# A graph-attention and hypergraph block: attention weights from the masked sum over the neighbours instead of from scores

### What is the reference?

```python
# layer 0 (x: [64,128,256], adj: [64,128,128], mask: [64,128])
q, k = jnp.split(X @ Wqk, 2, axis=-1)
v = X @ Wv
agg = jnp.einsum('bij,bjd->bid', adj, k * mask[:, :, None])
w = inv_scale * mask * jnp.einsum('bid,bid->bi', q, agg)
L = jax.nn.softmax(w, axis=1)[:, :, None] * v
x = _layernorm(x + L)
# layer 1, H = (adj != 0): hypergraph_conv(x, W1) -> relu -> layer_norm -> hypergraph_conv(., W2)
# with out = Dn * H @ (Be * H^T @ (x @ W^T)) + b
x = _layernorm(x + y + x)      # y is the output of the second convolution
```

### What was edited?

The weights are computed as w_i = sum_d T_id (sum_j (adj mask)_ij x_jd). T is now laid out by rows (node on the partition, 24 products of 256 columns in place of 12 of 512). The masked sum over the neighbours is a product of its own, `agg_product`, in split fp32r from the third group on, in plain fp32 for the first two. GpSimd masks the transposed adjacency by a column per group (`at_m`) and makes its low part and that of x; ScalarE makes the two high parts. VectorE's dots run over 256 columns instead of 128. The loads of adj and of the broadcast mask rows are gone. In TensorE's order, half of the V product and the transpose of p move ahead of W1 blocks 2 and 3, and the c2 product moves behind W1 block 1; `final_sum` moves behind the softmax scale on VectorE. The low part of W2 loses its two extra columns (258 to 256), some spacers are added in SBUF, the z product signals by halves, and the last step and the last group have another order of small work and stores, which the cut diff shows in part.

```diff
+        w2_hi, w2_lo = sb("w2_hi", [P, HC, W2ROW], F32R), sb("w2_lo", [P, HC, D], F32R)
+        sb("spacer_x", [P, 16])
 
         x_in = sb("x_in", [P, 2, GR, D])
         xt_in = sb("xt_in", [P, 2, DC, GN])
         at_in = sb("at_in", [P, 2, GR, N])
-        a_in = sb("a_in", [P, 2, GR, N])
-        mask_in = sb("mask_in", [P, 2, GR, N])
+        mcol = sb("mcol", [P, NG, GR])
+        at_m = sb("at_m", [P, GR, N])
+        at_hi, at_lo = sb("at_hi", [P, GR, N], F32R), sb("at_lo", [P, GR, N], F32R)
+        x_hi, x_lo = sb("x_hi", [P, GR, D], F32R), sb("x_lo", [P, GR, D], F32R)
         xt_hi, xt_lo = sb("xt_hi", [P, DC, GN], F32R), sb("xt_lo", [P, DC, GN], F32R)
-        tt = sb("tt", [P, DC, GN])
-        am = sb("am", [P, GR, N])
-        dot_junk = sb("dot_junk", [P, GR, N])
...
@@ -110,6 +114,7 @@
         hve = sb("hve", [P, GR])
         rs = sb("rs", [P, GR])
         u0 = sb("u0", [P, GR, W2N])
+        sb("spacer_u", [P, 24])
...
-        ps_t = ps[:, 0:2, :]
+        ps_agg = ps[:, 2:4, :].rearrange("p a (b d) -> p (a b) d", d=D)
         ps_v = ps[:, 0:2, :].rearrange("p a (b d) -> p (a b) d", d=D)
-        ps_s = ps[:, 2, :].rearrange("p (g n) -> p g n", g=GR)
         ps_w = ps[0:GR, 2, 0:N]
...
@@ -172,9 +177,8 @@
         x_loaded = [sem("x_loaded_even"), sem("x_loaded_odd")]
         xt_loaded = [sem("xt_loaded_even"), sem("xt_loaded_odd")]
         at_loaded = [sem("at_loaded_even"), sem("at_loaded_odd")]
-        am_loaded = [sem("am_loaded_even"), sem("am_loaded_odd")]
...
 
             def load_over(old, m):
 
                 sp.wait_ge(s["rr_ready"], old.n + 1)
                 sp.wait_ge(s["cnt_ready"], (old.n + 1) * GR)
+                sp.wait_ge(s["at_m_ready"], old.n + 1)
                 load_at(m)
-                sp.wait_ge(s["am_ready"], old.n + 1)
-                load_am(m)
                 sp.wait_ge(s["r1_ready"], (old.n + 1) * GR)
                 load_x(m)
 
...
-            def split_product(o, w, m, first, last):
+            def split_product(o, w, m, first, last, low=None):
 
                 for j, (a, b) in enumerate(((1, 0), (0, 1), (0, 0))):
-                    mm = nc.tensor.matmul(o, w[a], m[b], start=first and j == 0, stop=last and j == 2)
+                    mm = nc.tensor.matmul(o if low is None or b == 0 else low, w[a], m[b], start=first and j == 0,
+                                          stop=last and j == 2)
                 return mm
...
                 pe.wait_ge(s["xt_lo_ready"], n.n + 1)
                 wait(pe, s["r1_ready"], n.n * GR)
-                for c in range(DC):
-                    if n.n == 0:
-                        pe.wait_ge(s["m_lo_ready"], c + 1)
-                    for co in range(DC):
-                        mm = split_product(ps_t[:, co, :],
-                                           (m_hi[:, c, co * P:(co + 1) * P], m_lo[:, c, co * P:(co + 1) * P]),
-                                           (xt[0][:, c, :], xt[1][:, c, :]), c == 0, c == DC - 1)
-                mm.then_inc(s["t_done"], 1)
-
-            def s_product(n, o):
-                pe.wait_ge(s["tt_ready"], n.n + 1)
-                wait(pe, s["gp_ready"], n.n)
                 for k in range(GR):
                     for c in range(DC):
-                        mm = nc.tensor.matmul(o[:, k, :], tt[:, c, k * N:(k + 1) * N],
-                                              xt_in[:, n.par, c, k * N:(k + 1) * N], start=c == 0, stop=c == DC - 1)
-                mm.then_inc(s["s_done"], 1)
+                        if n.n == 0 and k == 0:
+                            pe.wait_ge(s["m_lo_ready"], c + 1)
+                        mm = split_product(ps_v[:, k, :], (xt[0][:, c, k * N:(k + 1) * N], xt[1][:, c, k * N:(k + 1) * N]),
+                                           (m_hi[:, c, :], m_lo[:, c, :]), c == 0, c == DC - 1)
+                mm.then_inc(s["t_done"], 1)
+
+            def agg_product(n, o):
+
+                wait(pe, s["gp_ready"], n.n)
+                if n.n < SPLIT_FROM:
+                    pe.wait_ge(s["at_m_ready"], n.n + 1)
+                    pe.wait_ge(x_loaded[n.par], 16 * (n.half + 1))
+                    for k in range(GR):
+                        mm = nc.tensor.matmul(o[:, k, :], at_m[:, k, :], x_in[:, n.par, k, :], start=True, stop=True)
+                else:
+                    pe.wait_ge(s["at_lo_ready"], n.n + 1 - SPLIT_FROM)
+                    for k in range(GR):
+                        pe.wait_ge(s["x_lo_ready"], (n.n - SPLIT_FROM) * GR + k + 1)
+                        mm = split_product(o[:, k, :], (at_hi[:, k, :], at_lo[:, k, :]),
+                                           (x_hi[:, k, :], x_lo[:, k, :]), True, True)
+                mm.then_inc(s["agg_done"], 1)
 
...
             def v_product(n, ks=ALL, xt=xt_parts):
+                if ks[0] == 0:
+                    pe.wait_ge(s["tt_ready"], n.n + 1)
                 for k in ks:
                     for c in range(DC):
...
-            def z_product(g):
+            def z_product(g, o=ps_zt):
 
                 pe.wait_ge(s["gp_ready"], g.n + 1)
-                wait(pe, s["u0_ready"], g.n * GR)
-                for k in range(GR):
-                    pe.wait_ge(s["x1_ready"], g.n * GR + k + 1)
-                    for c in range(DC):
-                        mm = nc.tensor.matmul(ps_zt[:, c, k * N:(k + 1) * N], x1[:, g.par, k, c * P:(c + 1) * P],
+                if g.n < NG - 1:
+                    wait(pe, s["u0_ready"], g.n * GR)
+                for c in range(DC):
+                    for k in range(GR):
+                        if c == 0:
+                            pe.wait_ge(s["x1_ready"], g.n * GR + k + 1)
+                        mm = nc.tensor.matmul(o[:, c, k * N:(k + 1) * N], x1[:, g.par, k, c * P:(c + 1) * P],
                                               gp[:, g.par, k, :], start=True, stop=True)
-                mm.then_inc(s["z_done"], 1)
+                    mm.then_inc(s["z_done"], 1)
 
             def w1_product(g, hcs):
                 for hc in hcs:
-                    if hc == 2:
+                    if hc == 2 and g.n < NG - 1:
                         wait(pe, s["f_ready"], g.n * GR)
...
-            def w2_product(g, k):
+            def w2_product(g, k, split=False):
                 if k >= 2:
                     pe.wait_ge(s["u0_ready"], g.n * GR + k - 1)
                 for hc in range(HC):
+                    if split and hc == HC - 1:
+                        q_transposes(g, ps_q)
                     if k == 0:
                         pe.wait_ge(s["h_lo_ready"], g.n * HC + hc + 1)
                     mm = split_product(ps[:, W2_BANK[k], 0:W2N],
                                        (h_hi[:, hc, k * N:(k + 1) * N], h_lo[:, hc, k * N:(k + 1) * N]),
-                                       (w2_hi[:, hc, :], w2_lo[:, hc, :]), hc == 0, hc == HC - 1)
+                                       (w2_hi[:, hc, 0:W2N], w2_lo[:, hc, :]), hc == 0, hc == HC - 1,
+                                       ps[:, W2_BANK[k], 0:D])
                 mm.then_inc(s["w2_done"], 1)
...
-            def step(g, n, last, early=()):
+            def step(g, n, last, end=False):
                 t_product(n)
                 z_product(g)
-                s_product(n, ps_s)
+                agg_product(n, ps_agg)
                 w1_product(g, (0,))
                 w_transpose(n)
+                w1_product(g, (1,))
                 if last:
                     c2_split_product(last)
-                w1_product(g, (1,))
                 g_product(n)
-                if early:
-                    v_product(n, early)
-                    p_transpose(n)
+                v_product(n, HALVES[0])
+                p_transpose(n)
                 w1_product(g, (2, 3))
-                if not early:
-                    p_transpose(n)
-                v_product(n, ALL[len(early):])
+                v_product(n, HALVES[1])
                 if not last:
                     pe.wait_ge(s["w2_lo_ready"], 1)
                 for k in range(3):
                     w2_product(g, k)
-                q_transposes(g, ps_q)
-                w2_product(g, 3)
+                if not end:
+                    q_transposes(g, ps_q)
+                w2_product(g, 3, end)
...
@@ -500,12 +508,22 @@
 
             def t_copy(n):
                 act.wait_ge(s["t_done"], n.n + 1)
-                nc.scalar.copy(tt[:], ps_t).then_inc(s["tt_ready"], 1)
-
-            def zt_high(g):
-                act.wait_ge(s["z_done"], g.n + 1)
+                nc.scalar.copy(tt[:], ps_v).then_inc(s["tt_ready"], 1)
+
+            def at_high(m):
+                act.wait_ge(s["at_m_ready"], m.n + 1)
+                act.wait_ge(s["agg_done"], m.n)
+                nc.scalar.copy(at_hi[:], at_m[:]).then_inc(s["at_hi_ready"], 1)
+
+            def x_high(m):
+                act.wait_ge(x_loaded[m.par], 16 * (m.half + 1))
+                act.wait_ge(s["agg_done"], m.n)
```

(129 more changed lines are left out.)

59 lines of the change are left out of this document (29 added, 30 removed).

### What does the profiler show before the change?

The page is one execution under the profiler, slowest core; times in us unless marked ns, Lnnn a source line. Parts: engine busy times, 40 slices in busy tenths (PEclk is TensorE's granted clock), DMA queues, the critical chain, the costliest instruction groups (busy, mean ns, idle before and its releaser), DMA issues. The chain is left out here.

```text
span 406.6 us, 8038 instructions
## 1 busy us (share of the span) xinstructions
PE 394.6 (97%) x2696; PEld 357.6 (88%) x2696; DVE 336.5 (83%) x1098; ACT 283.5 (70%) x499; POOL 218.0 (54%) x200
## 2 busy tenths in 40 slices
PE   7999999999999999999999999999999999999893
PEld 6889989999898999989899998989999898999681
DVE  3477898897979889798988979798897979887875
ACT  3549575868859586885958678595868859584672
POOL 1835456565555656555565655556565555644122
PEclk9999999999999999999999999999999999999999
DMA  8821407140441615044161513416160441411102
GB/s 258 307 74 42 167 3 207 54 171 37 96 165 54 206 54 184 24 110 151 54 206 55 164 44 93 168 54 206 54 183 25 97 164 54 155 54 27 52 1 104
DMA packets 19489, 44.50 MB, mean 109 GB/s; under 512 B 4340, under 2 KB 4468, under 8 KB 19444
## 3 DMA queue, kind: packets, MB, share of 16 engines
q1 hardware_dynamic: 19016, 43.20, 32.4%
q10 hardware_dynamic: 432, 0.79, 0.5%
HBM read 35.56 MB, written 8.42 MB: 108 GB/s over the span
## 5 line engine op out<-in xcount | busy, mean ns | idle before, releaser
L271 PE MATMUL ps<-w_hi,h_lo 128*128 128x258 f32 x256 | 74.0, 289 | 0.0
L271 PE MATMUL ps<-w_hi,h_hi 128*128 128x258 f32 x256 | 73.0, 285 | 0.0
L271 PE MATMUL ps<-w_lo,h_hi 128*128 128x258 f32 x256 | 72.3, 282 | 0.0
L999 POOL TENSOR_TENSOR q<-sq 128x512 f32<-128x512 f32 x31 | 43.2, 1395 | 41.2 <-ACT sq L520 41.2
L271 PE MATMUL ps<-zt_hi,w_lo 128*128 128x512 f32 x128 | 53.6, 419 | 0.0
L513 ACT ACTIVATE h<-ps,vec_cols 128x512 f32<-128x512 f32 x64 | 43.8, 685 | 13.1 <-PE ps L271 11.4
L988 POOL TENSOR_TENSOR u_lo<-u,u_hi 128x512 fp32r<-128x512 f32 x28 | 36.2, 1291 | 29.4 <-ACT u_hi L527 24.9
L271 PE MATMUL ps<-zt_hi,w_hi 128*128 128x512 f32 x128 | 50.7, 396 | 0.0
L271 PE MATMUL ps<-zt_lo,w_hi 128*128 128x512 f32 x128 | 50.5, 395 | 0.0
L543 ACT ACTIVATE x<-r,nmr,rstd 128x256 f32<-128x256 f32 x64 | 33.3, 591 | 23.2 <-DVE nmr L722 23.2
L271 PEld LDWEIGHTS ps<-w_lo,h_hi 128*128 128x128 f32 x256 | 48.8, 191 | 0.0
(11 more groups left out here) (132 smaller groups left out, 1110.9 us busy)
## 6 DMA issues: line engine op xcount, KB each, us to landing
xt_in<-in_xt SPq DMA_DIRECT2D x16, 512.0 KB, 7.5
x_in<-in_x SPq DMA_DIRECT2D x16, 512.0 KB, 7.1
out_x<-y SPq DMA_DIRECT2D x15, 512.0 KB, 2.6
at_in<-in_adj_t SPq DMA_DIRECT2D x16, 256.0 KB, 5.2
a_in<-in_adj SPq DMA_DIRECT2D x16, 256.0 KB, 5.4
mask_in<-in_nodemask SPq DMA_DIRECT2D x16, 256.0 KB, 6.0
dn_rows<-dn_dram SPq DMA_DIRECT2D x16, 256.0 KB, 4.7
f<-in_w_t SPq DMA_DIRECT2D x2, 512.0 KB, 9.1
```

What stands on the lines that cost most here:

```text
L271: mm = nc.tensor.matmul(o, w[a], m[b], start=first and j == 0, stop=last and j == 2)
L999: Q.tensor_tensor(q1[:, half, :], sq[:, 2 * half, :], sq[:, 2 * half + 1, :], ALU.add).then_inc(s["q1_ready"], 1)
```

### How long did it take before?

| | |
|---|---|
| median of 3 runs | 407.91 us (407.88 to 408.41) |
| the profiled execution: own time, span | 408.4 us, 406.6 us |
| granted TensorE clock | 0.998 |
| PE busy | 394.6 us (97%) |
| VectorE (DVE) busy | 336.5 us (83%) |
| ScalarE (ACT) busy | 283.5 us (70%) |
| GpSimd (POOL) busy | 218.0 us (54%) |
| 25 us in the middle (181 to 206): PE, DVE, ACT, POOL busy | 25.00, 22.07, 18.52, 15.15 us |
| 8 us each from 0 and from 8 us: PE busy, DMA share | 6.27 us, 0.77; 7.03 us, 1.00 |
| moved by DMA | 44.50 MB |

### What did the forecast say?

TensorE's columns were taken to set the 23.7 us step, with a VectorE loop almost as long. A net 0.7 us over 14 steps adds 10 us, the ends give back about 3.5: 414 us, range 398 to 426.

### What happened to the run time?

Run time went up by 45.9%.

The changed kernel takes 595.5 us (594.53 to 596.47, four runs) against 407.89 us before: a ratio of 1.459, 95% interval 1.457 to 1.461. The profiled execution took 596.47 us with a span of 594.7 us.

A forecast was written before the change was run, and what follows sets the result against it.

The forecast's parts named there:

- 2.6 us of x_lo: On GpSimd, just after xt_lo and ahead of the next rs: 2.6 us of added work.
- the ring: First T matmul over last h_lo to end of xt_lo, through VectorE: 23.3 us before, about 24.4 us after.
- 0.4 us of slack: Before the change, the loop through VectorE was some 0.4 us shorter than TensorE's 23.7 us step.
- The 0.7 us a step of its sum: Net loss taken for each regular step: 0.7 us, over 14 steps 10 us.
- The dots: On VectorE, right after zt_lo: twice the columns, by an estimate 0.5 us more a step.
- a stop of TensorE at the transpose of w: In each step, TensorE may stop at the transpose of w for up to 0.6 us.
- TensorE's saving: Split sum 0.35 us, T by rows and narrower W2 0.15: 0.5 us a step, 7 us in all, if nothing waits.
- The ends: Fewer loads ahead of the first step and the new order of the last group give back about 3.5 us.
- The strongest way to the other side: VectorE and ScalarE take later W1 blocks in present waits; TensorE dense; 7 and 3.5 us come: 398 us. Faster: chance 0.35.

### Why was the prediction wrong?

The direction was right, the size was not: 414 us (398 to 426) was forecast, and the kernel took 595.5 us against 407.9. The longer ring that was forecast is part of that, but a small one. The main cause of the measured outcome had no place in the prediction at all.

**The main cause: a load issued too late for its new reader.** The changed kernel masks the adjacency of the next-but-one group, and splits it, in the middle of a step, and ScalarE's part stands ahead of a hidden block. SyncE, which works in order, still issued that load behind the round trip of dn: dn leaves at 293.43 us, the load is issued at 296.23, lands after 5.1 us, and ScalarE, idle for 11.15 us, starts hidden block 1 only at 302.97. TensorE idles for 7.06 us and then runs at a granted clock of 0.50, which is 1.2 GHz, with 215 ns between starts of 256 columns in place of 120. The mean step is 36.97 us long, against 23.72 before. With the loads of the adjacency and of x issued at the start of the step, ahead of dn, and nothing else changed, the kernel took 471.7 us: 123.8 of the 187.6 us. TensorE's shown busy time fell with it, from 443.9 to 404.1 us, as its clock came back to 0.994. With the DMAs left in their late order but other, already loaded data read in their place, it took 472.4 us, so it is the wait and not the order of the traffic. With the adjacency alone early it took 494.9 us, since ScalarE's high part of x then waited 38.5 us in all for x, the next load of the queue. The step of the prediction that failed is this: it put the wait for these loads at nothing. It counted the dropped loads as a gain at the start and named 2.6 us of x_lo on GpSimd, but not the masking and ScalarE's cast in the middle of the step, and it never asked when their inputs land. The kernel before showed how little room there was: its mask rows landed 0.8 us before they were read at the end of the step. The Trainium skill, page "DMA: Bandwidth & Descriptors", section "Rules for kernel authors", advises to issue a DMA early and to wait late; the runs agree, with 123.8 us between the two orders of issue.

**The new order: the ring is real, its price was set too low.** The prediction said that TensorE's columns set the 23.7 us step with 0.4 us of slack to a ring through VectorE (from the first T matmul over the last h_lo to the end of xt_lo), and that half of V, moved ahead of the later W1 blocks, makes the ring 24.4 us. The 0.7 us a step of its sum equal these 24.4 less 23.7. With the loads early the step measured 28.1 us, and the time from the last h_lo to the end of xt_lo was the 7.4 us of before, so all of the growth lies ahead of the last h_lo. Taking the reorder out of that kernel saved 20.4 us, 1.48 us a step, twice the 0.7. That this is what half of V lasts does not show that it is half of V: TensorE's wait for VectorE at the transpose of p, moved ahead with it, took 1.5 us a step (20.6 us in all) and went away too. The prediction did not have that wait, and how the two share the 20.4 us stays open.

**GpSimd's x_lo was seen and mispriced.** The prediction named 2.6 us of x_lo ahead of the next rs, as a matter of GpSimd's queue, and added nothing for it. The main delay came by another way: VectorE was held while GpSimd ran, and rs, which needs VectorE's hve, was late through that. In the kernel with early loads and the old order hmu, an operation on four elements a row, rose from 0.18 to 1.12 us; it ended when x_lo ended. p_row rose from 0.31 to 1.01 us, and h_lo from 0.70 to 0.97 us in the mean of four a step. With GpSimd's three added operations cut to slivers the kernel fell from 451.3 to 416.0 us. These 35.3 us are the second largest part of the loss, and no term of the sum held them. The shorter holds make up some 2.3 of the 2.7 us a step; the rest may be GpSimd's shorter queue.

**The dots: priced about right.** 0.5 us a step was the estimate. Dots of 128 columns, with all of the above taken out too, made the kernel 5.4 us faster, 0.39 us a step. The prediction named a stop of TensorE at the transpose of w, up to 0.6 us, beside it. The runs show the two to be nearly one cost, for that stop fell from 5.6 to 0.5 us in all when the dots were halved. As the 0.7 us of the sum equal the ring without either, neither seems to have been added to the time.

**TensorE's saving: less than half of it came.** The prediction expected up to 0.5 us a step, 7 us in all, if nothing waits. With late loads, reorder, GpSimd's added work and long dots all gone, TensorE is 97% busy and waits for zt_lo only twice, 1.1 us in all, so its columns set the step again. That step is 23.60 us in the mean against 23.72 before, and 23.49 in most steps against 23.71: some 0.2 us are saved.

**The ends: the sign was wrong.** Fewer loads at the start and the new order of the last group were to give back 3.5 us. In the same kernel the part ahead of the first xt_lo is 1.3 us longer than before the change, and the part behind the last 2.4 us longer, where TensorE waits 3.3 us for a low part of the last group's hidden block. So it took 410.5 us, above the 407.9 of before, although its steps are shorter. The strongest way to the other side, 398 us, supposed a dense TensorE and both gains. TensorE was dense there, and the gains were not.

The parts, in the order in which they were taken out: 123.8 us late loads, 20.4 reorder, 35.3 GpSimd's added operations, 5.4 longer dots, 2.6 left. Another order of taking them out could share them differently.

### What carries over to other kernels?

When a change moves the first reader of a loaded tile to an earlier place in the step, follow the queue that issues the load: what it waits for ahead of the issue, plus the landing time, against the place of the new reader. A list of added busy time shows nothing of it, and an engine with 30% idle time can still hold all others if the new instruction stands in front of what they need. Where VectorE is in the ring, every GpSimd operation on SBUF has a second price: what VectorE wants to start while it runs. A piece moved ahead on one engine brings its own wait with it: look at what it needs from the others, and not only at how long it lasts. And a saving on the busiest engine is worth something only if the ring through the others is shortened by as much.

### What did the runs show of the hardware that was not expected?

- A VectorE operation of four elements a row can take 1.12 us in place of 0.18, while a GpSimd operation with SBUF operands is running; it ended within 0.01 us of it, and with GpSimd's operation cut to slivers it took 0.17 in 13 of 14 steps. It goes both ways: at_m on GpSimd took 2.06 us in place of 1.04 beside VectorE's `base`.
- VectorE's dots, with one input in PSUM, were not slowed by GpSimd: in the kernel with both loads early all 64 took 0.41 to 0.43 us, most of them beside u_lo.
- After 7.06 us without a matmul TensorE's granted clock was 0.50 in the stretch from 305.4 to 312.0 us. In the run with both loads early, where the longest wait within a step is 1.6 us, it was 1.00 in a whole step in the middle.
